# Two convolution taps before the first h product, and u's silu one place earlier, in the first turn of a Mamba and mixture-of-experts block

**Profile.** How to read it: one execution, slowest core, us unless ns; L and a number is a source line. 1 busy time by engine, 2 the same in 40 slices (tenths; PEclk the granted TensorE clock), 3 DMA queues, 4 the chain that set the end, 5 groups by cost and what they waited for, 6 DMA issues and landing times.

```text
span 1389.2 us, 17937 instructions
## 1 busy us (share of the span) xinstructions
PE 1332.7 (96%) x6178; PEld 1050.0 (76%) x6178; DVE 969.5 (70%) x1116; ACT 627.2 (45%) x1024; POOL 413.8 (30%) x224
## 2 busy tenths in 40 slices
PE   7798799999999999999999999999999999999999
PEld 4454477787777787888888877888888888888887
DVE  5899867799999776689888775689888733111111
ACT  6787466765565346543543246543443222111111
POOL 0000045688898511123332120123332111111111
PEclk9899999999999999999999999999999999999999
DMA  6244426866677754554565654554565555555552
GB/s 226 84 151 159 167 92 224 298 231 235 221 268 265 284 201 162 194 168 148 187 205 192 260 197 159 189 184 142 174 203 197 200 201 192 194 182 181 181 182 90
DMA packets 90797, 266.43 MB, mean 192 GB/s; under 512 B 11473, under 2 KB 11601, under 8 KB 90337
## 3 DMA queue, kind: packets, MB, share of 16 engines
q1 hardware_dynamic: 85408, 258.26, 53.9%
q10 hardware_dynamic: 5312, 7.16, 1.5%
HBM read 207.58 MB, written 57.80 MB: 191 GB/s over the span
## 4 chain that ended last, share of the span: by engine, by line
PE 77%; DVE 14%; issue 4%; ACT 3%; DMA 0%; POOL 0%; ACTq 0%; DVEq 0%
PE ps_hg L483 23%; PE ps_h L483 21%; PE ps_y L483 16%; PE ps_y L640 8%; DVE st L1203 7%; PE ps_mid L560 6%; DVE y_rows L1209 2%; DVE st L1194 1%; PE ps_mid L524 1%; ACT dA L851 1%; DVE u L1106 1%; DVE u L1094 1%; PE ps_h L552 1%; PE ps_mid L539 0%; DMA in_w<-in_in_wT_dram 0%
## 5 line engine op out<-in xcount | busy, mean ns | idle before, releaser
L1474 POOL TENSOR_TENSOR h_lo<-h_tmp,h_hi 128x512 fp32r<-128x512 f32 x128 | 256.9, 2007 | 726.7 <-ACT h_hi L926 664.6
L483 PE MATMUL ps_h<-x_hi,w_split 128*128 128x512 f32 x1024 | 347.0, 400 | 2.4 <-DVE x_lo L1262 1.8
L483 PE MATMUL ps_hg<-x_hi,wg_split 128*128 128x512 f32 x1024 | 345.1, 398 | 0.8 <-DVE h_tmp L1333 0.8
L1203 DVE TENSOR_TENSOR_SCAN st<-dA,st 128x1024 f32<-128x1024 f32 x128 | 306.0, 2400 | 0.0
L1333 DVE TENSOR_TENSOR h_tmp<-h_tmp,ps_hg 128x512 f32<-128x512 f32 x128 | 88.1, 688 | 297.4 <-PE ps_hg L483 293.8
L483 PE MATMUL ps_y<-w_split,h_hi 128*128 128x512 f32 x1024 | 255.0, 396 | 0.2 <-ACT h_hi L926 0.2
L926 ACT ACTIVATE h_hi<-h_tmp 128x512 fp32r<-128x512 f32 x128 | 80.6, 630 | 343.3 <-DVE h_tmp L1333 343.3
L483 PEld LDWEIGHTS ps_h<-x_hi,w_split 128*128 128x128 f32 x1024 | 193.0, 188 | 42.9 <-DVE x_lo L1262 2.1
L483 PEld LDWEIGHTS ps_hg<-x_hi,wg_split 128*128 128x128 f32 x1024 | 192.4, 188 | 40.7 <-issue 1.2
L483 PEld LDWEIGHTS ps_y<-w_split,h_hi 128*128 128x128 f32 x1024 | 187.9, 188 | 38.0 <-ACT h_hi L926 0.6
L920 ACT ACTIVATE h_tmp<-ps_h 128x512 f32<-128x512 f32 x128 | 76.2, 595 | 288.8 <-PE ps_h L483 288.8
(11 more groups left out here) (147 smaller groups left out, 1101.9 us busy)
## 6 DMA issues: line engine op xcount, KB each, us to landing
w_split<-split_scratch SPq DMA_DIRECT2D x192, 512.0 KB, 4.9
wg_split<-split_scratch SPq DMA_DIRECT2D x96, 512.0 KB, 4.4
split_scratch<-w_split SPq DMA_DIRECT2D x64, 512.0 KB, 3.9
b_all<-xd_scratch SPq DMA_DIRECT2D x64, 256.0 KB, 4.1
split_scratch<-wg_split SPq DMA_DIRECT2D x32, 512.0 KB, 3.1
w_raw<-in_W_dram SPq DMA_DIRECT2D x14, 1024.0 KB, 7.9
wg_raw<-in_Wg_dram SPq DMA_DIRECT2D x7, 1024.0 KB, 9.2
dA<-in_x_dram SPq DMA_DIRECT2D x4, 1024.0 KB, 8.0
```

The costliest lines, as they stand in the source:

```text
L483: mm = pe.matmul(out_, lhs[a], rhs[c], start=first and q == 0, stop=last and q == len(sides) - 1)
L1203: dve.tensor_tensor_scan(flat[1], flat[0], flat[1], 0.0, ALU.mult, ALU.add).then_inc(scan_done, 1)
L1474: pool.tensor_tensor(h_lo[:, j, :], h_tmp[j % 2][:], h_hi[:, j, :].bitcast(F32), ALU.subtract).then_inc(hl_ready, 1)
```

**Timings so far.**

| what | value |
|---|---|
| time, median of 3 (lowest, highest) | 1389.78 us (1389.37, 1391.2) |
| the profiled execution: time, span | 1390.95 us, 1389.2 us |
| PE, DVE, ACT, POOL busy | 96%, 70%, 45%, 30% of the span |
| granted TensorE clock, mean | 0.994 |
| PE busy in 190 to 200, 200 to 210, 210 to 220 us | 10.00, 9.04, 9.24 us |
| idle of DVE ahead of the first h product (starts at 185.09 us) | 4.85 us |
| taps 1 and 2 of batch 1 on DVE, eight instructions from 185.70 us | 8.48 us |
| second h product on DVE, start | 194.10 us |
| silu of u for batch 1 on ACT, four instructions from 195.87 us | 2.18 us |

**Computes.**

```python
# x (4, 512, 512), ctx (4, 512, 256); 16 states, 4 taps, 7 routed experts, top 3
h = einsum('ed,bld->bel', in_proj_w, ctx)                 # (4, 512, 512)
u = silu(causal_conv4(h, conv_w) + conv_b)                # 4 taps, one filter per channel
dt_lo, Bm, Cm = split(einsum('ke,bel->bkl', x_proj_w, u))
delta = softplus(dt_proj_w @ dt_lo + dt_proj_b)
state = state * exp(delta * A) + delta * u * Bm           # 512 steps
y = (sum_n state * Cm + D * u) * silu(layernorm(x))
x = x + tanh(g_xattn) * y
z = layernorm(x)
out = silu(z @ Ws1) * (z @ Wsg) @ Ws2                     # shared expert
p = softmax(z @ gate_w + gate_b)                          # top 3 by p + biases, renormalised
for e in range(7):
    out += (silu(z @ W1[e]) * (z @ Wg[e]) @ W2[e]) * w[e]
x = x + tanh(g_ffn) * out
```

**Patch.** In the first turn DVE does taps 0 and 1 (eight instructions) ahead of the first h product, and tap 2 behind it, where it did tap 0 ahead, and taps 1 and 2 behind. As the places of `late` move by one, the mean and variance of z come ahead of the third h product and no longer behind it, and its normalisation ahead of the fourth and no longer behind it. ACT does the four silus of u behind the first h_hi, ahead of the copy of the router's columns, where they stood behind the second h_hi. Nothing else changes.

```diff
                 def after(j):
                     if j == 0:
-                        if some(b) and m is not None:
+                        if m is not None:
                             front_silu(m)
                         router_columns(b)
                     if j == 1:
-                        if b == 0:
-                            front_silu(m)
                         router_rows(b)
...
                 def shared(p):
-                    late = 2 if b == 0 else 0
-                    if late and p < late:
-                        front_conv(m, (p,))
+                    late = 1 if b == 0 else 0
+                    if late and p == 0:
+                        front_conv(m, range(DC - 2))
                     if p == late:
                         front_conv(m, (DC - 2,))
                     if p == late + 2:
```

**After the run.** Change in run time: -0.13%.

The changed kernel takes 1387.9 us (median; 1386.72 to 1389.42) against 1389.8 us of the kernel before, run beside it (1388.2 to 1391.57). The ratio is 0.9987, with a 95% interval of 0.9982 to 0.9993: 1.9 us less by the medians, 1.8 us by the ratio, which is less than 0.2%.

The account below looks back on a forecast made before the run. The prediction took TensorE (PE) to bound the first turn, so only its 2.4 us of waits could be gained; waits for h_hi and delta, 0.2 + 0.5 us, gave -0.7 us: 1389.0 us, range 1387.2 to 1390.7.

Parts of the forecast that it names:

- the prediction's sum: PE's waits gained in the first turn, from dt_x, h_hi and delta: -0.7 us, with -1.2 us as the most.
- PE sets the end of this turn, and the early second h product is worth nothing to it: First turn, shared expert: TensorE bounds; the second h product is freed, but PE, busy from 190 to 200 us, gains nothing.
- dt_x comes about 1 us earlier; what dt0 no longer waits for it, ccols waits longer for init1's copy: First turn: dt_x's 0.5 us wait goes, but ccols, released by an unmoved ACT chain, takes that 0.5 us back.
- The early exp takes away the waits for h_hi and delta, 0.2 + 0.5 us: Router's exp, for which ACT waited 2.82 us, comes about 2 us earlier; PE's waits of 0.2 + 0.5 us go.
- The 0.8 us behind the ranking in the next step stays: Next step: PE's 0.8 us wait behind the ranking stays, as that chain starts from a gate product of PE.
- The way to the other side: Router's columns: ACT waits for tap 2, slowed by GpSimd; PE stands at the transposes 1 to 2 us, giving 1391 us.

Follow-up runs that it names:

- the six kernels: The kernel before, the changed one, and four runs: normalisation alone; all but normalisation; all, init1's copy first; normalisation alone, init1's copy first; ratios 0.9982 to 1.

**Why the prediction held, and which of its terms was too small.**

The kernel got 1.9 us faster by the medians (ratio 0.9987, interval 0.9982 to 0.9993); 1389.0 us was forecast and 1387.9 us was measured, inside the range of 1387.2 to 1390.7. The forecast gain was 0.7 us, with 1.2 us as the most that the prediction's sum allowed. The measured gain is over twice the one and beyond the other; it lies in the range only because the range reached further down than the sum did.

What the names below mean: among the products of the shared step PE does pieces of the next batch's state-space block. In their order these are x_proj, init0, dt0, init1, dt1, ccols, dt2, init2, dt3, init3 and z0. The dt pieces need dt_x, which DVE makes. The fourth gate product lies between init1 and dt1, and the down products, which need the high part of h (h_hi), begin behind ccols. Each piece leaves a result that ACT reads ("init1's copy", delta, c_cols) before a later piece can use the buffer.

The main cause is the place of z's normalisation, which moved ahead of the fourth h product with the change's renumbering. Before, it stood on DVE (1.91 us) between the fourth h product and the router's logits; ACT waited 2.82 us ahead of the router's exp, with the fourth h_hi, dt1's delta and c_cols queued behind it, and PE waited for all three. With that one move made alone on the kernel before, the stretch of PE from x_proj to z0 fell by 1.49 us, from 23.31 to 21.82 us (21.73 us with the whole change), and the time by as much as with the whole change (0.9987 of before, 0.9978 to 0.9996). With the whole change but that move the stretch fell by 0.76 us, to 22.55 us. The two parts shorten the same wait, so either does part of the other's work; the normalisation alone does nearly all of it.

- **PE sets the end of this turn, and the early second h product is worth nothing to it.** Right. PE went from the first up product to x_proj in 20.44 us before and 20.39 us after (20.30 to 20.62 us over the six kernels), though DVE now took up the second h product as soon as its gate product was there, and no longer about two us later.
- **dt_x comes about 1 us earlier; what dt0 no longer waits for it, ccols waits longer for init1's copy.** Right in the main. dt_x ended 7.18 us behind PE's start of x_proj before and 5.49 us after, 1.69 us earlier: it started 0.79 us earlier, and it took 0.68 us and no longer 1.58 us, as GpSimd was idle beside it. The shorter duration was not in the prediction, and no run shows whether it comes with the silus or with the earlier mean and variance, behind which GpSimd's operations had stood. PE gained 0.70 us ahead of dt0 and lost 0.68 us at ccols. With that copy put first on ACT the wait at ccols went, and the stretch fell by a further 0.99 us. But the step was told as if the 0.5 us were then lost altogether. In the kernel with all but the moved normalisation 0.76 us stayed, since the fourth gate product lies between dt0 and ccols, and its h product, the logits and the exp come earlier with it. Beside the moved normalisation this was worth 0.09 us, which can't be told from nothing: with that move alone nothing was left to gain between ccols and dt2 (4.16 us, as with the whole change). So the sum wasn't touched by it.
- **The early exp takes away the waits for h_hi and delta, 0.2 + 0.5 us.** The mechanism was right: against x_proj the exp came 2.58 us earlier, where about 2 us was said. But the term was too small; it is the step that missed. The starts of PE's rows give 1.08 us from ccols to dt2 (5.24 us before, 4.16 after), where the two waits said 0.16 + 0.47 = 0.63 us, and a further 0.40 us from dt2 to init2 (0.63 to 0.23 us), where PE's rows showed no wait at all: the wait for c_cols stood only with the weight loads, as 0.4 us. 1.08 + 0.40 = 1.48 us in place of 0.7 us; the third release, c_cols, wasn't in the prediction. A wait in a matmul's row is the gap behind the modelled end of the one before; these matmuls show 0.39 us each and follow each other every 0.23 us, so some 0.2 us of each stall lies hidden under the modelled end. The Trainium skill, Perfetto Trace Analysis, "Tensor Engine Instruction (MATMUL, LD_WEIGHTS)", says that a matmul's end is computed from its size and not observed; the trace agrees, with 0.39 us against 0.23 us.
- **The 0.8 us behind the ranking in the next step stays.** Nearly: 0.83 us before, 0.57 us after. It is 0.25 us of the gain that the sum put at nothing. The stretch from z0 to that product, the fourth gate product of the next step, has two values over the six kernels, 24.4 us (the changed one, and the normalisation alone) and 24.65 us (the other four). Before and after differ there in the first compare of the ranking, 0.72 against 0.46 us; in all six traces that compare ends some 0.07 us behind the GpSimd operation then running, so the two values are two positions of GpSimd's operations against PE's. No single part of the change goes with them in the runs, and what sets them stays open.
- **The way to the other side: ACT is held by tap 2 ahead of the router's columns, PE stands at their transposes, and the kernel takes 1391 us.** It came about in part and cost PE nothing. ACT stood 0.83 + 1.07 us between the silus, and the columns were copied at 190.07 to 190.64 us, 0.50 us ahead of PE's transposes at 191.14 us.

**What to carry to other kernels.**

Size a stall on TensorE by the starts of its rows, against the same rows where nothing waits, and look at the weight loads' waits too: the matmul rows showed 0.63 us where 1.48 us were to be had. When a change renumbers places, list every piece that moves with it; here the one that moved along, and not the ones in the change's name, gave 1.49 us by itself, where the whole change gave 1.58 us. Gains on one queue of releases don't add: normalisation 1.49 us, the rest of the change 0.76 us, together 1.58 us, until the next release in the queue (init1's copy) was moved as well and gave 0.99 us more.

**What the runs showed of the hardware.**

DVE and GpSimd slow each other, and in the ranking's compares DVE waits out a whole operation of GpSimd. The eight instructions of taps 0 and 1, made while GpSimd was idle (its next operation began at 182.46 us), took 5.50 us, 0.69 us each; the four of tap 2, beside two operations of GpSimd, took 4.82 us, 1.2 us each. GpSimd's two took 1.74 and 1.75 us, where its operation at 182.46 us, with DVE idle, took 1.29 us. The changed kernel, GpSimd and then DVE:

```profile
185.51 1.74 POOL L1472 TENSOR_TENSOR h_lo<-h_tmp,h_hi 128x512 fp32r<-128x512 f32 x1 [1.76 <-ACT h_hi L926]
187.20 1.75 POOL L1478 TENSOR_TENSOR wg_split<-wg_raw,wg_split 128x512 fp32r<-128x512 f32 x1
```

```profile
176.63 5.50 DVE L1092 SCALAR_TENSOR_TENSOR u<-dA,conv_w,u 128x509 f32<-128x509 f32 x8
...
184.68 4.82 DVE L1092 SCALAR_TENSOR_TENSOR u<-dA,conv_w,u 128x511 f32<-128x511 f32 x4
```

The same holds for dt_x, which took 1.58 us before, beside a GpSimd operation of 1.29 us, and 0.68 us after, when GpSimd was idle; and for the compares of the ranking, tiny ones of 49 columns, which took up to 1.33 us each beside GpSimd's operations of 1.3 us, and 0.20 us behind them. The kernel before, GpSimd and then DVE:

```profile
203.45 1.29 POOL L1480 TENSOR_TENSOR wg_split<-wg_raw,wg_split 128x512 fp32r<-128x512 f32 x1
...
236.12 1.32 POOL L1480 TENSOR_TENSOR wg_split<-wg_raw,wg_split 128x512 fp32r<-128x512 f32 x1
...
241.12 1.32 POOL L1469 TENSOR_TENSOR w_split<-w_raw,w_split 128x512 fp32r<-128x512 f32 x1
```

```profile
203.70 1.58 DVE L1153 TENSOR_TENSOR dt_x<-xdbl,dt_x 16x512 fp32r<-16x512 f32 x1 [3.84 <-ACT xdbl L815]
...
236.79 0.72 DVE L1299 TENSOR_TENSOR st<-biased 128x49 f32<-128x49 f32 x1
...
241.19 1.31 DVE L1299 TENSOR_TENSOR st<-biased 128x49 f32<-128x49 f32 x1
...
242.54 0.20 DVE L1299 TENSOR_TENSOR st<-biased 128x49 f32<-128x49 f32 x1
```

The Trainium skill, SBUF — State Buffer, "Who interferes with whom", says that a DVE instruction with two inputs in SBUF contends with a GpSimd instruction that reads SBUF, since its second input comes through the shared read interface, and calls the shared pair of ports an exclusive lock. The trace agrees with that: 1.31 us against 0.20 us for a compare of the same line, the longer one ending where GpSimd's operation ends (242.50 against 242.44 us). Two inputs aren't the whole of it here: the four instructions of z's normalisation, with one 128x512 input each, took 1.91 us in the kernel before, with GpSimd idle, and 2.90 us where the normalisation alone was moved, beside a GpSimd operation of 1.37 us.
